# Another interleaving of two batches' instruction streams in a four-layer attention kernel

## The chip, the cores and the metric

One core of a Trainium2 chip runs the whole program. The metric is device time in microseconds, the median of several executions. In the profile PE is TensorE's matmuls, PEld its weight loads, DVE VectorE, ACT ScalarE, POOL GpSimd and SP the engine that issues most of the DMAs.

## What is computed

Four attention layers in a row on x of shape (8, 256, 32, 32), each batch by itself, 1024 positions (T) of 256 channels, all in 32 bits:

- layer 0: 32 latent channels; softmax(theta phi) g, projected by w_o and added to x; then the same with 128 fixed concepts as keys and values
- layer 1: softmax(q k) v with 32 channels in q and k, times gamma, added to x
- layer 2: group norm, one head of 256 channels, projection, added to x
- layer 3: group norm, 8 heads of 32 channels, projection, layer norm over channels, added to x

```
x = L0(x)   # two attentions of 32 latent channels, residuals
x = L1(x)   # softmax(q^T k) v * gamma + x
h = group_norm(x); x = x + proj(softmax(q k^T / 16) v)
h = group_norm(x); x = layer_norm(wo(ctx of 8 heads)) + x
```

## The kernel before

**Front and back.** Each batch b is cut in two. front(b) is layers 0 to 2, back(b) is layer 3. front(b+1) and back(b) run side by side: they use different buffers and different banks of PSUM (0 to 3 and 4 to 7). So the program is front(0), then seven merged rounds, front(b+1) with back(b), then back(7). In back(7) there is no front left, so there the steps of layer 3's first round of four heads are merged with the maxima of the second.

**Slots.** On each engine front and back are Python generators; what one yields between two yields is a slot, some instructions with their semaphore waits. An engine takes its instructions in the order in which they are written, so a waiting slot holds up everything behind it, of the other batch too. The order is written out as run lengths in `ORDER`: counts of slots, alternating, the first count for the second stream (back in "both", maxima in "last"), the next for the first stream:

```python
def turns(part, engine):
    return [first for n, count in enumerate(ORDER[part, engine]) for first in [n % 2 == 1] * count]

def merged(part, engine, first, second):
    for of_first in turns(part, engine):
        next(first if of_first else second)
        yield
```

All seven merged rounds use the same lists. Within front, and within back, the order is fixed by the generators.

**Front on TensorE** (130 slots, F0 to F129). F0 l0_qk projects q and k of layer 0, F1 l0_g the values (line 580). F2 to F9 are eight maxima tiles: each computes 128 rows of scores (line 530), whose maximum VectorE takes (line 1141); two pairs of banks take turns, so tile n waits for the reduction of tile n-2. F10 l0_shift makes a row of the negated maxima (line 537) that ScalarE copies into the stacked operand. F11 to F27 are eight steps, scores (line 544), exp on ScalarE (line 942), weighing (line 596). F28 and F29 l0_lat_sum add up the latents; VectorE divides them and SP sends them through DRAM and back, two DMAs one behind the other; F30 l0_wo projects them (line 617, 32 rows). F31 l0_enc, F32 l0_s2, F33 l0_t2, F34 l0_lat_sum are the concepts' attention, with a maximum m2, a difference d2 and an exp between s2 and t2; F35 is the second l0_wo. F36 to F69 are layer 1 in the same pattern, F36 l1_qk, F37 and F38 l1_v, F39 to F46 maxima, F47 shift, then two chunks of four steps (lines 544, 672), each ended by l1_total (F58, F69, line 690), whose reciprocal VectorE takes (line 1191, released to TensorE for the next chunk). F70 gn2_mean and F71 gn2_var belong to the group norm of layer 2, whose other parts are some fifteen short instructions of VectorE; F72 to F79 are l2_q and l2_k, F80 and F81 l2_v, F82 to F89 maxima, F90 shift, F91 to F128 two chunks (lines 762 to 765, 672), F128 l2_total, F129 l2_proj, to which VectorE adds the residual (l2_res). l2_res starts the next round on both sides.

**Back on TensorE** (253 slots, S0 to S252). S0 gn3_mean, S1 gn3_var, S2 and S3 l3_q, S4 and S5 l3_k, S6 and S7 l3_v (line 519). ScalarE makes a high part of q and k (line 958) and VectorE a low part (line 1136), and SP issues 24 DMAs that stack the parts of four heads into qs and ks (line 390, waiting for q's high parts, then the low, then k's). S8 to S39 are the 32 maxima tiles of four heads; S40 to S43 l3_q and l3_k of the other four heads, S44 to S47 shift, S48 to S129 sixteen steps of four scores and a weighing (lines 544, 857), with two totals (line 869). S130 to S161, S162 to S165 and S166 to S247 are the same for the second four heads, S248 and S249 l3_proj, S250 and S251 l3_var (line 897), and S252 waits for l3_std. In the steps VectorE and GpSimd each add the exps of two heads (lines 1316 and 485), and an exp waits for the add two steps before. At the end of back VectorE takes two reciprocals (rstd, line 1360), each followed by two pairs of products, l3_n and l3_g, and ScalarE adds the last bias (l3_out, line 1075) after each l3_g and takes the second l3_std after the first two l3_out.

VectorE has 85 front and 134 back slots, ScalarE 43 and 160, GpSimd 29 and 28, SP 4 and 15.

Of the kernel before, what the change touches and what calls it, by code (L numbers as in the profile page):

```python
# [58 lines left out]
for _name, _n in (("gn_w2", 2), ("gn_b2", 2), ("bq2", 2), ("bk2", 2), ("bo2", 2), ("gn_w3", 2), ("gn_b3", 2),  # L59
# [11 lines left out]

ORDER = {
# [10 lines left out]
    ("both", "ACT"): (  # L83
        0, 1, 6, 11, 1, 1, 1, 1, 11, 1, 36, 1, 2, 1, 1, 1, 4, 1, 3, 1, 14, 2, 1, 9, 2, 2, 1, 1, 23, 1, 3, 1, 6,
        1, 6, 1, 7, 1, 14, 1, 6, 1, 4, 1, 6, 1, 2,),
    ("last", "ACT"): (
        0, 66,),
    ("both", "DVE"): (
# [3 lines left out]
    ("last", "DVE"): (  # L92
        0, 1, 1, 1, 3, 1, 1, 2, 4, 1, 2, 5, 3, 1, 2, 1, 2, 1, 4, 1, 2, 1, 1, 1, 3, 1, 4,),
    ("both", "POOL"): (
        0, 9, 4, 1, 4, 1, 2, 2, 2, 2, 2, 5, 5, 1, 2, 1, 1, 2, 1, 1, 5, 4,),
    ("last", "POOL"): (
        0, 14,),
    ("both", "SP"): (
# [1320 lines left out]
```

## Time and profile before

| | |
|---|---|
| median of 3 runs | 3459.3 us (3456.09 to 3461.7) |
| the profiled execution | 3459.3 us, span 3457.5 us |
| mean granted clock of TensorE | 0.857 of 2.4 GHz |
| busy: PE, DVE, ACT, POOL | 89%, 58%, 34%, 30% |
| front(0), to 330 us; the seven merged rounds | 406 to 413 us each |
| back(7), from 3193 us | 264.5 us |

The span is that of the profiled execution, from the first to the last instruction. A time in the timeline is counted from its start; "[2.94 <-ACT hb]" behind a row is the idle time of the engine before it and what ended it.

### The profile page before, as it was taken

Reading aid. Unit: us, or ns where it says so; the run is one execution under the profiler, and the core shown is the slowest. Engines: PE = TensorE matmul, PEld = TensorE weight load, DVE = VectorE, ACT = ScalarE, POOL = GpSimd, SP = SyncE. Lnnn points to the kernel's source line nnn. Section 1 sums busy time; section 2 is a strip of 40 time slices with the busy share of each in tenths; the row PEclk is TensorE's granted clock in tenths of the full one; section 3 lists DMA queues with packets and bytes.
Section 4 is the critical chain, followed back from the end, with each engine's and each line's share of the span. In section 5 each row is a group of like instructions: output and inputs, shape, how many; then the busy total and the mean of one; then the engine's idle time right before and its main releaser. Section 6 shows DMA issues by size and latency. Waiting matters only on the chain.

```text
span 3457.5 us, 27670 instructions
## 1 busy us (share of the span) xinstructions
PE 3090.3 (89%) x10884; PEld 1609.0 (47%) x10884; DVE 2004.5 (58%) x1853; ACT 1174.9 (34%) x1736; POOL 1030.6 (30%) x435
## 2 busy tenths in 40 slices
PE   5778998989989898999989899898998989898886
PEld 2344544545445453545435454454545544354432
DVE  2242657555574656647574565746567465655576
ACT  1111251522525233342424325242243423243145
POOL 2002141411605115141233215150161422423044
PEclk7689797986989879898879979798798987899688
DMA  1000101020100201002010110102010020100300
GB/s 53 3 0 25 40 4 37 1 73 7 37 0 1 73 7 37 1 22 55 4 37 1 41 36 7 33 1 73 7 37 1 7 67 6 37 1 25 71 2 13
DMA packets 44803, 84.77 MB, mean 25 GB/s; under 512 B 24160, under 2 KB 24320, under 8 KB 43392
## 3 DMA queue, kind: packets, MB, share of 16 engines
q1 hardware_dynamic: 42496, 74.61, 8.7%
q0 software_dynamic: 2176, 8.39, 0.8%
q8 instruction: 85, 1.39, 0.2%
q14 instruction: 46, 0.38, 0.0%
HBM read 13.76 MB, written 10.49 MB: 7 GB/s over the span
## 4 chain that ended last, share of the span: by engine, by line
PE 68%; DVE 17%; ACT 6%; SPq 4%; issue 2%; POOL 1%; DMA 1%; DVEq 0%; ACTq 0%; POOLq 0%
PE ps L511 14%; PE ps L672 11%; PE ps L544 9%; PE ps L530 7%; DVE nmx_b L1141 6%; PE ps L857 6%; PE ps L765 5%; SPq L390 4%; PE ps L617 3%; PE ps L519 3%; PE ps L537 3%; DVE accb L1316 2%; DVE rden L1191 2%; PE ps L596 2%; PE ps L746 2%
## 5 line engine op out<-in xcount | busy, mean ns | idle before, releaser
L1027 ACT ACTIVATE prb<-ps 128x512 f32<-128x512 f32 x1024 | 556.5, 599 | 542.3 <-PE ps L544 474.5
L1141 DVE TENSOR_REDUCE nmx_b<-ps 128x1 f32<-128x1024 f32 x512 | 605.8, 1216 | 128.7 <-PE ps L530 127.4
L485 POOL TENSOR_TENSOR accb<-accb,prb 128x1024 f32<-128x1024 f32 x192 | 514.1, 2678 | 169.7 <-ACT prb L1027 161.5
L530 PE MATMUL ps<-ks,qs 96*128 96x512 f32 x960 | 457.1, 593 | 84.5 <-DVE nmx_b L1141 70.5
L1316 DVE TENSOR_TENSOR accb<-accb,prb 128x1024 f32<-128x1024 f32 x192 | 360.3, 1877 | 227.3 <-ACT prb L1027 225.0
L672 PE MATMUL ps<-pr,x_in 128*128 128x512 f32 x1024 | 488.5, 612 | 0.0
L485 POOL TENSOR_TENSOR accb<-prb 128x1024 f32<-128x1024 f32 x32 | 98.2, 3068 | 1164.8 <-ACT prb L1027 1111.6
L544 PE MATMUL ps<-qs,ks 97*128 97x512 f32 x960 | 393.9, 480 | 23.9 <-ACT prb L1027 12.1
L530 PEld LDWEIGHTS ps<-ks,qs 96*128 96x128 f32 x960 | 212.2, 259 | 332.3 <-DVE nmx_b L1141 254.9
L544 PEld LDWEIGHTS ps<-qs,ks 97*128 97x128 f32 x960 | 172.5, 195 | 278.6 <-ACT prb L1027 162.2
L942 ACT ACTIVATE pr<-ps 128x1024 f32<-128x1024 f32 x192 | 196.4, 1023 | 302.8 <-PE ps L544 215.5
L672 PEld LDWEIGHTS ps<-pr,x_in 128*128 128x128 f32 x1024 | 201.0, 197 | 194.4 <-issue 173.0
L857 PE MATMUL ps<-prb,vb 128*32 128x512 f32 x2048 | 278.4, 616 | 0.9 <-ACT prb L1027 0.9
L431 POOL TENSOR_TENSOR acc<-acc,pr 128x1024 f32<-128x1024 f32 x80 | 195.6, 2445 | 264.8 <-ACT pr L942 262.6
L511 PE MATMUL ps<-h,w 128*128 128x512 f32 x384 | 206.5, 690 | 40.6 <-DVE h L1195 38.2
L1141 DVE TENSOR_REDUCE nmx_f<-ps 128x1 f32<-128x1024 f32 x192 | 226.6, 1214 | 18.2 <-PE ps L746 13.7
L511 PE MATMUL ps<-hb,w 128*128 128x512 f32 x384 | 196.9, 661 | 24.5 <-ACT hb L951 22.9
L765 PE MATMUL ps<-q2k 128*128 128x512 f32 x768 | 199.7, 396 | 0.0
L431 POOL TENSOR_TENSOR acc<-pr 128x1024 f32<-128x1024 f32 x40 | 94.8, 2370 | 300.3 <-ACT pr L942 300.3
L1191 DVE RECIPROCAL rden<-ps 128x512 f32<-128x512 f32 x32 | 107.4, 3355 | 132.6 <-PE ps L690 131.2
L1323 DVE RECIPROCAL rdenb<-ps 128x512 f32<-128x512 f32 x32 | 107.3, 3354 | 100.5 <-PE ps L869 100.4
L765 PEld LDWEIGHTS ps<-q2k 128*128 128x128 f32 x768 | 146.3, 190 | 37.9 <-issue 6.0
(148 smaller groups left out, 3296.2 us busy)
## 6 DMA issues: line engine op xcount, KB each, us to landing
qs<-part SPq DMA_DIRECT2D x180, 128.0 KB, 2.3
ks<-part SPq DMA_DIRECT2D x180, 128.0 KB, 2.4
x_in<-in_x POOLq DMA_DIRECT2D x8, 1024.0 KB, 5.8
xd<-xm SPq DMA_DIRECT2D x8, 1024.0 KB, 4.6
out<-prb SPq DMA_DIRECT2D x32, 256.0 KB, 2.0
q2k<-part SPq DMA_DIRECT2D x24, 128.0 KB, 2.4
w<-in_weights SPq DMA_DIRECT2D x1, 2592.0 KB, 10.4
latents<-rden SPq DMA_DIRECT2D x16, 128.0 KB, 2.3
```

The costliest lines, as they stand in the source:

```text
L431: pool.tensor_tensor(into[:], pr[:, (s - 1) % 2, :, :] if jg == 1 else into[:], pr[:, s % 2, :, :], ALU.add).then_inc(summed[n].sem, 1)
L485: pool.tensor_tensor(accb[:, 2:4, :], prb[:, (s - 1) % 2, 2:4, :] if j == 1 else accb[:, 2:4, :], prb[:, s % 2, 2:4, :], ALU.add)\
L511: mm = pe.matmul(ps[0:m, bank, :], wcol(name, kt, m0, m), src[:, kt, cols(ic)], start=kt == 0, stop=kt == CH - 1)
L530: mm = pe.matmul(ps[:, bank + jc, :], queries[0:STACK, tile(it)], keys[0:STACK, cols(jc)], start=True, stop=True)
L544: return pe.matmul(ps[:, bank, :], keys[0:ROW + 1, tile(jt)], queries[0:ROW + 1, cols(ic)], start=True, stop=True)
L672: mm = pe.matmul(ps[:, 2 + ch, :], v[:, jt, tile(ch)], pr[:, s % 2, j, :], start=jt == 0, stop=jt == NT - 1)
L765: mm = pe.matmul(ps[:, j, :], kpart[:, kt, keys], qpart[:, kt, cols(ic)], start=False, stop=kt == CH - 1 and kpart is kl2)
L857: mm = pe.matmul(ps[L * g:L * g + L, back0 + 2, :], vb[:, jt, L * (QUAD * u + g):L * (QUAD * u + g + 1)], prb[:, s % 2, g, :], start=jt == ...
L942: act.activation(pr[:, s % 2, :, :], ps[:, 0:2, :], ACT.Exp).then_inc(exped[n].sem, 1)
L1027: act.activation(prb[:, s % 2, g, :], ps[:, turn3[score_use(s, g) % 3], :], ACT.Exp)\
L1141: dve.tensor_reduce(nmx[side][:, head, it:it + 1], ps[:, bank:bank + 2, :], AX.XY, ALU.max, negate=True).then_inc(max_sb[n].sem, 1)
L1316: dve.tensor_tensor(accb[:, 0:2, :], prb[:, (s - 1) % 2, 0:2, :] if j == 1 else accb[:, 0:2, :], prb[:, s % 2, 0:2, :], ALU.add)\
```

## The change

Only the run lengths in `ORDER` change, for TensorE, ScalarE, VectorE and GpSimd in the merged rounds and for TensorE and VectorE in back(7). SP's order, ScalarE's and GpSimd's in back(7), every instruction, wait and buffer stay.

```diff
--- before.py
+++ after.py
@@ -71,28 +71,28 @@
 
 ORDER = {
     ("both", "PE"): (
-        0, 1, 1, 1, 3, 2, 1, 1, 1, 1, 2, 4, 2, 1, 2, 2, 1, 1, 1, 1, 1, 1, 1, 1, 2, 2, 2, 2, 1, 1, 1, 1, 2, 2, 2,
-        2, 1, 1, 2, 1, 2, 1, 6, 1, 2, 1, 1, 1, 3, 1, 1, 1, 7, 1, 3, 1, 3, 1, 6, 1, 4, 1, 2, 1, 3, 1, 6, 1, 1, 1,
-        6, 1, 2, 1, 5, 1, 6, 1, 3, 3, 2, 1, 1, 1, 4, 1, 2, 1, 3, 1, 5, 1, 2, 1, 8, 1, 1, 4, 1, 2, 1, 1, 1, 1, 2,
-        2, 2, 1, 12, 1, 4, 1, 5, 2, 2, 2, 2, 1, 1, 2, 2, 1, 2, 1, 1, 1, 4, 1, 3, 2, 3, 2, 1, 1, 5, 1, 3, 1, 6,
-        1, 3, 1, 1, 2, 2, 1, 1, 1, 2, 1, 4, 1, 4, 3, 1, 1, 2, 1, 6, 1, 1, 1, 2, 1, 1, 1, 4, 1, 1, 2, 9, 1, 1, 1,
-        1, 1, 1, 1, 2, 1, 1, 1, 4, 2, 2, 2, 3, 3, 1, 2, 1, 5,),
+        0, 2, 1, 1, 1, 6, 1, 1, 2, 1, 1, 1, 1, 2, 1, 2, 2, 1, 1, 2, 1, 1, 1, 2, 2, 3, 2, 2, 1, 1, 2, 1, 1, 1, 5,
+        1, 2, 1, 2, 1, 6, 1, 2, 1, 6, 1, 2, 2, 2, 1, 4, 2, 5, 2, 5, 2, 4, 1, 2, 1, 9, 1, 4, 1, 1, 1, 2, 1, 3, 1,
+        5, 1, 7, 1, 1, 1, 4, 1, 4, 2, 2, 1, 8, 1, 4, 2, 2, 2, 2, 1, 2, 1, 1, 1, 2, 3, 11, 1, 4, 1, 6, 6, 2, 2,
+        2, 1, 2, 1, 2, 1, 1, 1, 1, 1, 2, 1, 2, 2, 3, 1, 2, 1, 5, 1, 3, 2, 2, 2, 1, 1, 3, 1, 6, 1, 4, 1, 1, 1, 2,
+        1, 3, 1, 4, 2, 6, 1, 1, 1, 4, 2, 2, 1, 4, 1, 10, 1, 1, 1, 1, 1, 1, 1, 2, 4, 4, 1, 2, 1, 3, 1, 1, 2, 1,
+        1, 3, 5, 1, 1, 1,),
     ("last", "PE"): (
-        0, 12, 1, 2, 2, 6, 1, 5, 1, 4, 1, 9, 2, 2, 2, 2, 1, 8, 1, 7, 2, 1, 1, 2, 1, 5, 2, 5, 1, 5, 2, 2, 1, 3,
-        3, 2, 7,),
+        2, 5, 1, 3, 2, 2, 1, 4, 1, 5, 1, 9, 1, 1, 1, 6, 1, 5, 1, 6, 2, 6, 2, 6, 1, 3, 1, 4, 1, 1, 1, 3, 1, 1, 1,
+        1, 2, 2, 2, 2, 1, 1, 1, 4, 3, 2, 1,),
     ("both", "ACT"): (
-        0, 1, 6, 11, 1, 1, 1, 1, 11, 1, 36, 1, 2, 1, 1, 1, 4, 1, 3, 1, 14, 2, 1, 9, 2, 2, 1, 1, 23, 1, 3, 1, 6,
-        1, 6, 1, 7, 1, 14, 1, 6, 1, 4, 1, 6, 1, 2,),
+        0, 1, 4, 1, 2, 12, 6, 1, 26, 1, 3, 1, 1, 1, 8, 1, 5, 1, 16, 1, 3, 2, 5, 1, 1, 10, 12, 1, 3, 1, 9, 1, 8,
+        1, 13, 1, 14, 1, 1, 1, 9, 1, 6, 1, 5,),
     ("last", "ACT"): (
         0, 66,),
     ("both", "DVE"): (
-        7, 1, 2, 2, 7, 2, 3, 2, 1, 4, 23, 2, 5, 1, 1, 3, 3, 2, 4, 8, 1, 1, 1, 1, 1, 2, 1, 1, 1, 1, 1, 3, 1, 1,
-        9, 2, 1, 1, 7, 1, 1, 2, 2, 1, 2, 1, 2, 1, 2, 1, 1, 1, 2, 2, 2, 2, 2, 2, 1, 1, 1, 1, 1, 1, 2, 2, 2, 1, 2,
-        1, 1, 7, 1, 3, 1, 2, 1, 2, 9, 2, 10, 1, 5, 4, 1, 3,),
+        5, 3, 4, 2, 1, 1, 2, 1, 1, 1, 1, 1, 1, 2, 18, 2, 4, 1, 1, 3, 4, 1, 4, 1, 4, 1, 2, 1, 4, 10, 1, 2, 1, 2,
+        1, 2, 9, 1, 1, 1, 1, 1, 5, 1, 2, 1, 2, 1, 1, 2, 2, 1, 1, 1, 1, 1, 1, 1, 1, 1, 1, 1, 1, 1, 2, 1, 1, 1, 1,
+        1, 1, 1, 1, 4, 2, 3, 3, 1, 1, 1, 2, 2, 2, 1, 2, 7, 11, 1, 2, 1, 8, 1, 1, 1, 1, 1, 4, 4, 1, 1,),
     ("last", "DVE"): (
-        0, 1, 1, 1, 3, 1, 1, 2, 4, 1, 2, 5, 3, 1, 2, 1, 2, 1, 4, 1, 2, 1, 1, 1, 3, 1, 4,),
+        4, 1, 2, 1, 1, 2, 2, 1, 1, 1, 2, 1, 2, 2, 1, 3, 8, 2, 3, 1, 2, 1, 3, 1, 1, 1,),
     ("both", "POOL"): (
-        0, 9, 4, 1, 4, 1, 2, 2, 2, 2, 2, 5, 5, 1, 2, 1, 1, 2, 1, 1, 5, 4,),
+        0, 9, 1, 1, 5, 1, 2, 3, 4, 3, 2, 2, 2, 1, 2, 1, 1, 1, 3, 2, 4, 2, 2, 3,),
     ("last", "POOL"): (
         0, 14,),
     ("both", "SP"): (
```

Expanded, the lists give for TensorE's front slots the number of back slots ahead of them:

| front slot | before | after |
|---|---|---|
| F1 l0_g | 1 | 0 |
| F2 first l0 maximum | 4 | 1 |
| F3 to F8 | 4, 5, 6, 8, 8, 8 | 2 each |
| F9 last l0 maximum | 8 | 3 |
| F10 l0_shift | 10 | 5 |
| F11 to F15 | 12, 12, 13, 14, 15 | 6, 7, 7, 8, 8 |
| F16 | 16 | 10 |
| F27, F28, F29 | 27, 29, 31 | 18, 20, 21 |
| F30 l0_wo | 37 | 26 |
| F31, F32, F33, F34 | 39, 40, 43, 44 | 28, 30, 36, 38 |
| F35 l0_wo | 51 | 44 |
| F36, F37, F38 | 54, 57, 63 | 46, 46, 48 |
| F39 to F46 l1 maxima | 67 to 92 | 52 to 68 |
| F47 l1_shift | 98 | 77 |
| F58 l1_total | 128 | 110 |
| F59, F60, F61 | 129 each | 118, 122, 122 |
| F69 l1_total | 136 | 131 |
| F70, F71 gn2 | 148, 152 | 142, 146 |
| F72 to F77 l2_q, l2_k | 157 to 162 | 152 each |
| F82 to F89 l2 maxima | 171 to 186 | 160 to 171 |
| F90 l2_shift | 192 | 176 |
| F128 l2_total, F129 l2_proj | 253, 253 | 251, 252 |

On VectorE the start of a round is, before: gn3's statistics, mean, dev, l0_qk_lo, dev_sq, var, l0_qk_lo, l0_v, inv, scale, ms, bias, h, two low parts of q, the first l0 maximum. After: the statistics, both l0_qk_lo, l0_v, mean, dev, dev_sq, var, two l0 maxima, inv, one, scale, ms, one, bias, one, h, one, then the first low part. At a round's end, before: rstd, n, g, n, g, rstd, n, g, n, l2_inverse, l2_normed, then l2_res with the last g. After: rstd, n, g, n, l2_inverse, g, l2_normed, rstd, n, g, n, then l2_res with the last g. On ScalarE the last l2 exp stood behind the second l3_std and now stands behind the first.

In back(7), before, twelve slots of the steps stand ahead of the first maximum of the second round on TensorE; after, two maxima stand ahead of the first step, and the last of the 32 maxima stands behind the last step.

## Rows read from the trace of the kernel before

**Rows 1.** The page, part 1: busy time, share of the span, instructions of each engine.
```profile
PE 3090.3 (89%) x10884; PEld 1609.0 (47%) x10884; DVE 2004.5 (58%) x1853; ACT 1174.9 (34%) x1736; POOL 1030.6 (30%) x435
```

**Rows 2.** Two merged rounds by the windows view: busy and count per engine, TensorE's granted clock.
```profile
1562.00:1968.00 406.00, 376.24 (x1360) 196.18 (x1360) 248.15 (x231) 146.81 (x217) 128.16 (x53) 0.88 0.10 25
1968.00:2378.00 410.00, 379.32 (x1361) 199.04 (x1362) 248.97 (x232) 146.82 (x217) 127.84 (x53) 0.87 0.10 25
```

**Rows 3.** One round by stage: length, PE, PEld, DVE, ACT, POOL busy, clock, DMA.
```profile
1968.10:2003.40 35.30, 28.80 (x108) 18.40 (x108) 22.14 (x33) 8.59 (x10) 0.00 (x0) 0.86 0.48 120
2003.40:2034.30 30.90, 30.59 (x98) 15.52 (x98) 22.99 (x20) 11.52 (x11) 15.33 (x7) 0.78 0.00 0
2034.30:2075.40 41.10, 40.01 (x128) 21.82 (x127) 24.14 (x26) 5.62 (x7) 1.43 (x2) 0.71 0.03 7
...
2158.20:2171.70 13.50, 9.93 (x25) 3.80 (x24) 5.71 (x4) 3.55 (x5) 7.98 (x3) 0.75 0.85 188
...
2188.00:2221.00 33.00, 24.04 (x47) 11.56 (x48) 32.76 (x41) 1.50 (x2) 0.00 (x0) 0.55 0.00 0
...
2361.60:2378.20 16.60, 10.98 (x19) 4.41 (x20) 9.93 (x12) 1.44 (x2) 0.65 (x1) 0.79 0.29 95
```

**Rows 4.** TensorE's timeline at a round's start: start, us, line, operation, [idle before].
```profile
1968.12 3.70 PE L511 MATMUL ps<-x_in,w 128*128 128x512 f32 x8 [0.84 <-DVE xm L1290]
1971.80 3.74 PE L580 MATMUL ps<-w,x_in 128*128 128x32 f32 x32
...
1978.67 5.80 PE L511 MATMUL ps<-hb,w 128*128 128x512 f32 x8 [2.94 <-ACT hb L951]
...
1999.44 0.77 PE L530 MATMUL ps<-ks,q2k 96*128 96x512 f32 x2 [1.51 <-DVE nmx_f L1141]
...
2003.45 2.04 PE L530 MATMUL ps<-ks,qs 96*128 96x512 f32 x4 [1.65 <-DMA ks<-part]
```

**Rows 5.** VectorE's timeline in that stretch, and the difference d2 later on.
```profile
1971.98 0.16 DVE L1219 COPY gn_mean_sb<-ps 128x2 f32<-128x2 f32 x1 [1.18 <-PE ps L721]
...
1976.26 0.42 DVE L1254 COPY vg<-ps 128x256 f32<-128x256 f32 x1
...
2065.34 1.23 DVE L1266 TENSOR_TENSOR h<-ps,m 128x1024 f32<-128x1024 f32 x1
```

**Rows 6.** The DMA queue's timeline at a round's start and in back(7), then a landing time.
```profile
1985.23 7.51 SPq L390 DMA_DIRECT2D qs<-part  x12
1992.78 8.80 SPq L390 DMA_DIRECT2D ks<-part  x12
...
3268.96 15.12 SPq L390 DMA_DIRECT2D q2k<-part  x24
...
ks<-part SPq DMA_DIRECT2D x180, 128.0 KB, 2.4
```

**Rows 7.** TensorE's timeline behind the first total of layer 1.
```profile
2162.82 0.73 PE L544 MATMUL ps<-q2k,ks 97*128 97x512 f32 x2 [2.46 <-DVE rden L1191]
2164.66 1.22 PE L544 MATMUL ps<-q2k,ks 97*128 97x512 f32 x2 [1.11 <-ACT pr L942]
2165.68 6.08 PE L672 MATMUL ps<-pr,x_in 128*128 128x512 f32 x8
```

**Rows 8.** The page, part 5: the maxima of layer 3 and a reciprocal.
```profile
L1141 DVE TENSOR_REDUCE nmx_b<-ps 128x1 f32<-128x1024 f32 x512 | 605.8, 1216 | 128.7 <-PE ps L530 127.4
...
L1191 DVE RECIPROCAL rden<-ps 128x512 f32<-128x512 f32 x32 | 107.4, 3355 | 132.6 <-PE ps L690 131.2
```

**Rows 9.** TensorE's timeline at a round's end.
```profile
2361.60 1.13 PE L690 MATMUL ps<-acc,ones 128*128 128x512 f32 x2 [0.39 <-POOL acc L437]
2367.50 9.38 PE L511 MATMUL ps<-h,w 128*128 128x512 f32 x16 [4.77 <-DVE h L1195]
```

**Rows 10.** TensorE's timeline in back(7): the first steps of round 0.
```profile
3278.61 0.96 PE L544 MATMUL ps<-qs,ks 97*128 97x512 f32 x3 [1.11 <-ACT qs L931]
```

**Rows 11.** The instructions of line 1316: duration min/median/max in ns.
```profile
L1316 DVE TENSOR_TENSOR accb<-accb,prb x192: 1207/1696/3236, 463.5 to 3421.6; 128x1024 f32<-128x1024 f32 x192
```

## The prediction

> **What bounds the kernel now.** I read the page's busy table first, then one merged round cut into stages, then TensorE's timeline for its gaps, and VectorE's, ScalarE's and the DMA queue's only around those gaps. TensorE is busy for 3090.3 of 3457.5 us, VectorE for 2004.5 [rows 1]: the kernel is TensorE's, and what can be won or lost is its idle time and the time it runs at 1.2 instead of 2.4 GHz. The run is 330 us of front(0), seven merged rounds of 406 to 413 us and 264.5 us of back(7). I work on the round from 1968.1 to 2378.2 us. Its 410 us hold 379.3 us of TensorE work [rows 2]; the lost time sits in a few places [rows 3]: the start (clock 0.86, then 0.78 and 0.71), 13.5 us around 2158 (9.93 busy, clock 0.75), 33 us around 2188 (24.04 busy, VectorE 32.76: here VectorE is the bound) and the last 16.6 us. The rest is nearly solid at full clock. The same pattern stands in each of the seven rounds.
>
> **What the change does.** No instruction is added or removed; all queues hold the same work in another order. So nothing of the sum comes from operation costs, only from what stands beside what. From the table of slots: the front runs ahead of the back, by 5 to 10 of TensorE's back slots in layer 0, up to 24 in layer 1, up to 17 in layer 2. I place the new order by hand on the durations of the old round, stage by stage, t counted from the start of l0_qk.
>
> **Stage A, start of a round: a loss of 3.5 us.** Before, gn3_mean follows l0_qk at once and VectorE copies the mean at t = 3.9 (1971.98); the projections of hb start at t = 10.55, after a gap of 2.94 us [rows 4, 5]. After, l0_g (3.74 us) stands ahead of gn3_mean on TensorE, and both l0_qk_lo and the copy of l0_g (0.42) ahead of the mean on VectorE: ScalarE's third high part ends at about 6.9, so l0_qk_lo ends at 8.1, l0_v at 8.6, and the mean is copied there instead of at 3.9. Then five layer-0 maxima, 1.21 us each [rows 8], stand between var and the first of layer 3's projections on VectorE: by my placing hb is ready at 17.5, not 10.5. TensorE fills this with seven maxima tiles at VectorE's pace. The second l3_q then ends at about 23.9 and its high part at 24.7, against 17.1 before. From that moment the DMA queue issues 24 stacking transfers, 7.51 + 8.80 us, and the last lands 2.4 us later [rows 6]: 18.3 us from high part to first maximum of layer 3 before (2003.45), so t = 43 after, not 35.3. SP's own order is unchanged, so the two latents transfers behind them are not held. TensorE has work to 37.9 (l3_k, l0_shift, l3_v, three l0 scores, one weighing) and idles about 5 us before that maximum, where it idled 1.65 before. At that point it is 7.7 us late with 3.7 us of front work done early: +4.0.
> The 32 maxima that follow are thinner at first: 12 instead of 21 of them lie between here and F28, and the front steps F16 to F27 run with 1.5 tiles each instead of more; TensorE was at 0.78 of its clock here [rows 3], and the stretch now has 3.4 to 6.8 us less of half-clock time in it. I take back 3.9. But then 18 tiles instead of 11 lie between F28 and F34, and there the chain l0_s2, m2, four maxima, d2, exp, l0_t2 (1.2 + 4.9 + 1.2 us on VectorE and about as much again as the difference for the exp, with the hand-overs some 8.5) [rows 5, 8] has 3.5 us of TensorE work beside it, where before it had the two l3_q projections. That costs 3.4. Sum of A +3.5; bounds 0 (the clock comes back at once) to +6 (it doesn't).
> The second l0_wo (32 rows, at half clock both times) is now followed by two l3_shift groups at half clock instead of three scores: +1 (0 to 1.5).
>
> **Stage C, around l1's first total: a gain of 6.5 us.** Before, layer 3's steps run out here: TensorE waits 2.46 us for the reciprocal, 1.11 us for an exp, and the clock is at half afterwards, so that 6.08 us of weighing would have been about 3.5 [rows 7]. After, eight back slots (4.4 us) stand behind l1_total and four between l1's next score and the one after. Gaps 3.57, clock 3: 6.5. Bounds 3 to 7: VectorE's reciprocal (3.36 us [rows 8]) now also stands ahead of a layer-3 add that gates exps.
>
> **Stage D, the second group norm of layer 2: a loss of 4.4 us.** From l1's second total to l2_q there are 21 layer-3 maxima in both orders. VectorE needs 21 x 1.21 + 3.35 + 1.3 + 1.4 + 2.7 us and small ones = 33 to 34 us, as the trace has it [rows 3, 8]; no change. But before, six maxima were already done by then, beside l1's weighings; after, one. The other five come behind l2_q: ten tiles and eight low parts, two value copies and eight layer-2 maxima now share VectorE, and l2_max and the first l3_shift wait for it (1.5 us by my placing). Placed through to the last l2_max, the stage ends at +92.8 us (85.8, and 7.0 for the 15 back slots that it is still behind), against 94.4 with 6.0 us of l1 work in it that is already done after: +4.4. Bounds 0 to 6.
>
> **Stage E, end of a round: a loss of 1.3 us.** Before, the last wait is 4.77 us for VectorE's reciprocal and normalisation [rows 9]. After, l3_var(1) (1.9 us) falls into that gap, but TensorE then also waits for l3_std(1), which waits for l3_out, which waits for an l3_g that now stands behind l2_inverse; ScalarE loads the square-root table once more (1.28). l2_total to l2_proj becomes 1.07 + 6, not 5.9, with l3_var filled in; then rstd (3.35) and three products stand ahead of l2_res on VectorE, about 1 us beyond the projections. Bounds 0 to 2.5. What hides the rest is only the projection (9.38 us, partly at half clock).
>
> **Tail, back(7): +1 us.** The first two maxima of round 1 now stand ahead of every step of round 0. They need the q2k stacks, issued from 3268.96 for 15.12 us and landing 2.4 us later = 3286.5; the steps started at 3278.61 [rows 6, 10]. So steps start 8 to 9 us late. VectorE was idle for 15 us of this part, and has 39 us of maxima there, so most comes back. Bounds -4 to +8.
>
> **Sum.** 3.5 + 1 - 6.5 + 4.4 + 1.3 = +3.7 us a round, x 7 = 26, + 1 = 27. The profiled run took 3459.3 us (span 3457.5, 1.8 around it), which is also the median of the three. 3459.3 + 27 = 3486.
>
> **Rivals.**
> Faster. The extra front work in stage A is not stopped by the stacks: if TensorE's clock stays up there, q is projected 2 to 3 us sooner, the maximum starts at 39 to 40, A and the wo term come to 0, and the ten tiles of D hide beside l2_q's and l2_k's 13.8 us. Then 1.3 + 1 - 6.5 = -4.2 a round, 3459.3 - 29 = 3430. For it: C's gain is two named gaps, A's and D's losses are my placing. It decides when A and D together cost less than 5.2 us.
> The clock. The 5 us gap before the first layer-3 maximum comes ahead of thin tiles (96 rows) and small matmuls. Before, a gap of 1.65 us, with 1.5 us ahead of it, was followed by half clock until 2017 [rows 3, 4]. If TensorE stays at half clock from there to F28, 12.7 us of work takes 25.4 instead of about 19.5: +6 a round, 3486 + 42 = 3528. The Trainium skill (TensorE: Matmul & The Clock Gate, "What's actually happening") says that the throttled state is the default and activity releases it; by that a longer gap can only make this more likely, the trace agrees for the short one, and no row here shows so long a gap at that place.
> Nothing. VectorE and TensorE hold the same work; the losses and the gain cancel within 7 us: under 1 us a round.
> That the order is not followed can't be: each queue runs in order. The adds of VectorE vary from 1.21 to 3.24 us [rows 11] with what GpSimd does beside them, and shift with the order; they are hidden in stages that TensorE bounds, but blur every term by a us.
>
> **Chances.** Forecast (slower, up to 1.5%) 0.43; the clock rival 0.13; faster 0.32; nothing 0.12. 0.2% is 7 us, about what this measurement can tell. Added bounds of the rounds run from -7 to +13 us, but they hardly fall together; the range for 8 in 10 is 3428 to 3524. The forecast's own is 3468 to 3510.
>
> **What would show it.** In the round's timeline: the first L530 on ks,qs 41 to 45 us after l0_qk (35.3 before) behind a DMA wait of some 5 us; the waits for rden and pr around l1's first total gone; the VectorE-bound stretch still 33 us; l2_total to l2_proj about 7 us with an L897 between; in back(7) a DMA wait of about 8 us ahead of the first q2k maximum. I am wrong if rounds are shorter than 406 us: then most likely the first wait is smaller, or the ten tiles of D cost nothing.

## The result and the profile after

The changed kernel takes 3546.7 us against 3457.9 us (medians of four runs each), a ratio of 1.025 with a 95% interval of 1.023 to 1.027: 89 us slower, where I had forecast 27 and a range that ended at 3524. One of the four runs of the changed kernel was slow, 4355.3 us at a granted clock of 0.62; it is left out of the ratio, and the others took 3543.0 to 3547.9 us. The profiled execution took 3545.2 us, its span is 3543.4. The merged rounds take 420.5 us on average (from one l0_qk to the next, six of them), before 409.1: seven times 11.4 us is 80 of the 89.

The page of the kernel after, part 1 and part 5 (the lines that answer to [rows 1], and those of the maxima's matmuls and VectorE's adds):

```profile
PE 3086.1 (87%) x10884; PEld 1615.2 (46%) x10884; DVE 2085.9 (59%) x1853; ACT 1173.1 (33%) x1736; POOL 1062.8 (30%) x435
...
L530 PE MATMUL ps<-ks,qs 96*128 96x512 f32 x960 | 452.9, 589 | 191.5 <-DMA ks<-part 112.3
L1316 DVE TENSOR_TENSOR accb<-accb,prb 128x1024 f32<-128x1024 f32 x192 | 428.3, 2231 | 200.3 <-ACT prb L1027 196.4
```

TensorE's busy time has not grown (3090.3 before), so over the whole span the loss is idle time. Part 5 already names its releaser: a DMA into ks. The view of TensorE's waits by releaser (us in total, times, longest) makes it exact, first after, then before:

```profile
PE ps L530 <- DMA ks<-part: 112.3, 15, 11.1
```

```profile
PE ps L530 <- DMA ks<-part: 13.1, 9, 7.4
```

99 us more, in 15 waits instead of 9. Some 23 of them stand ahead of the first maximum of layer 3, where I had forecast them (4.1 us a round in the mean of seven, 0.8 before). Where the other 76 are is seen when a round is cut at fixed slots, the same in both kernels: l0_qk (F0), the first score of heads 0 to 3 (S48), the end of their last score (S127), the first maximum of heads 4 to 7 (S130), the first of their shifts (S162), the first total of the end (S247), and the next l0_qk. The windows view of the round that starts at 1968.10 in the kernel before (length, busy us and count of PE, PEld, DVE, ACT, POOL, granted clock, DMA share, GB/s):

```profile
1968.10:2080.60 112.50, 103.33 (x364) 59.39 (x364) 69.90 (x80) 29.59 (x32) 16.76 (x8) 0.79 0.17 42
2080.60:2158.30 77.70, 75.71 (x305) 35.23 (x305) 45.18 (x33) 41.81 (x72) 42.96 (x17) 0.93 0.00 1
2158.30:2176.30 18.00, 14.43 (x42) 5.73 (x41) 9.09 (x6) 4.47 (x6) 9.62 (x4) 0.81 0.79 175
2176.30:2237.10 60.80, 51.84 (x119) 25.58 (x117) 52.65 (x61) 7.25 (x9) 4.24 (x3) 0.72 0.00 0
2237.10:2332.80 95.70, 94.81 (x440) 54.39 (x440) 45.74 (x33) 49.49 (x80) 45.06 (x19) 1.00 0.00 1
2332.80:2377.70 44.90, 38.91 (x106) 18.45 (x102) 26.01 (x20) 14.21 (x19) 9.20 (x5) 0.92 0.14 47
```

The same stretches of the same round in the kernel after:

```profile
2010.30:2146.10 135.80, 124.47 (x413) 69.81 (x413) 75.63 (x87) 31.83 (x34) 16.71 (x8) 0.77 0.15 37
2146.10:2213.10 67.00, 65.71 (x283) 29.27 (x282) 52.27 (x31) 41.33 (x72) 51.36 (x19) 1.00 0.00 1
2213.10:2230.00 16.90, 6.06 (x27) 1.76 (x25) 4.05 (x2) 3.66 (x5) 8.04 (x4) 0.80 0.83 186
2230.00:2300.90 70.90, 60.53 (x155) 32.98 (x155) 56.12 (x65) 7.00 (x10) 0.00 (x0) 0.76 0.00 1
2300.90:2397.20 96.30, 95.65 (x418) 54.86 (x418) 46.49 (x27) 48.58 (x79) 51.24 (x20) 0.95 0.00 1
2397.20:2433.50 36.30, 28.60 (x75) 12.19 (x74) 25.40 (x20) 14.19 (x18) 4.64 (x3) 1.00 0.15 51
```

Length less PE busy is idle time. It grows by 2.2, -0.7, +7.3, +1.4, -0.2 and +1.7 us: 11.6 of the round's 13.6 (this round is the longest of the six). The third stretch has the most of it. It is as long as before (16.9 against 18.0 us), but holds 6.06 us of TensorE work instead of 14.43. The eight us that are missing here were done elsewhere, and the stretch did not become shorter for it. What fixes its length stands on SP and TensorE; the timeline of both in the kernel after:

```profile
2213.10 7.50 SPq L390 DMA_DIRECT2D qs<-part  x12
2220.64 7.57 SPq L390 DMA_DIRECT2D ks<-part  x12
```

```profile
2215.18 1.07 PE L857 MATMUL ps<-prb,vb 128*32 128x512 f32 x8
2216.17 1.98 PE L672 MATMUL ps<-pr,x_in 128*128 128x512 f32 x4
2218.09 1.07 PE L869 MATMUL ps<-accb,ones 128*32 128x512 f32 x8
2229.99 1.22 PE L530 MATMUL ps<-ks,qs 96*128 96x512 f32 x2 [10.84 <-DMA ks<-part]
```

and in the kernel before:

```profile
2158.35 7.50 SPq L390 DMA_DIRECT2D qs<-part  x12
2165.89 7.57 SPq L390 DMA_DIRECT2D ks<-part  x12
```

```profile
2176.29 1.02 PE L530 MATMUL ps<-ks,qs 96*128 96x512 f32 x2
```

qs and ks are one buffer for both groups of four heads. SP may write the second group only when the last of the 64 scores of the first is done (it waits for scored[3]), then issues 24 transfers, 15.1 us, and the last lands about 2 us later: 17 us from the last score to the first maximum, whatever TensorE does meanwhile. Before, layer 1's first total and most of its second chunk (F58 to F64) lay over it, and the first maximum came 2.8 us behind the end of the last issue, without a wait. The new order has all of these ahead of the last score, and only F65, F66 and layer 3's total, 6 us, are left to lie over 17 us of transfers.

The rest of the round and the tail came about as forecast. Their rows after, for the start (answer to [rows 4]), the end of the round ([rows 9]) and back(7) ([rows 10]), on TensorE:

```profile
2053.91 2.04 PE L530 MATMUL ps<-ks,qs 96*128 96x512 f32 x4 [4.96 <-DMA ks<-part]
...
2416.74 1.13 PE L690 MATMUL ps<-acc,ones 128*128 128x512 f32 x2 [0.39 <-POOL acc L437]
2417.70 1.88 PE L897 MATMUL ps<-prb,ones_over_c 128*128 128x512 f32 x4
2423.08 7.13 PE L511 MATMUL ps<-h,w 128*128 128x512 f32 x16 [3.50 <-DVE h L1195]
2433.49 1.10 PE L511 MATMUL ps<-x_in,w 128*128 128x512 f32 x2 [3.27 <-issue]
...
3369.10 2.07 PE L530 MATMUL ps<-q2k 96*128 96x512 f32 x4 [8.34 <-DMA q2k<-part]
```

The first maximum of layer 3 comes 43.6 us after l0_qk behind a wait of 4.96 us (I had said 43 and 5; the mean of the seven rounds is 41.9 and 4.1), l2_total to l2_proj takes 6.3 us (I had said 7, with an L897 between), and back(7) has its wait of 8.3 us. The next l0_qk then waits 3.27 us, where it waited 0.84; I had put about 1 us there.

### The profile page after: what moved, and what is told of

The parts are those of the page before. It is cut to its first block, busy times and chain, and to the rows that moved or that the text cites. A ratio compares the mean times of both kernels' runs of the same rounds, so it can differ in the third digit from the quotient of the medians.

```text
span 3543.4 us, 27671 instructions
## 1 busy us (share of the span) xinstructions
PE 3086.1 (87%) x10884; PEld 1615.2 (46%) x10884; DVE 2085.9 (59%) x1853; ACT 1173.1 (33%) x1736; POOL 1062.8 (30%) x435
## 4 chain that ended last, share of the span: by engine, by line
PE 67%; DVE 16%; SPq 6%; ACT 5%; issue 3%; DMA 2%; POOL 2%; DVEq 0%; ACTq 0%; POOLq 0%
PE ps L511 13%; PE ps L672 11%; PE ps L530 9%; PE ps L544 8%; DVE nmx_b L1141 7%; SPq L390 6%; PE ps L857 6%; PE ps L765 5%; PE ps L519 3%; PE ps L617 3%; PE ps L537 2%; DVE rden L1191 2%; PE ps L596 2%; PE ps L746 1%; DVE nmx_f L1141 1%
## 5 line engine op out<-in xcount | busy, mean ns | idle before, releaser
L530 PE MATMUL ps<-ks,qs 96*128 96x512 f32 x960 | 452.9, 589 | 191.5 <-DMA ks<-part 112.3
L485 POOL TENSOR_TENSOR accb<-accb,prb 128x1024 f32<-128x1024 f32 x192 | 527.7, 2749 | 175.6 <-ACT prb L1027 167.7
L1316 DVE TENSOR_TENSOR accb<-accb,prb 128x1024 f32<-128x1024 f32 x192 | 428.3, 2231 | 200.3 <-ACT prb L1027 196.4
L544 PE MATMUL ps<-qs,ks 97*128 97x512 f32 x960 | 379.9, 471 | 9.8 <-ACT prb L1027 7.7
L511 PE MATMUL ps<-hb,w 128*128 128x512 f32 x384 | 206.0, 691 | 18.9 <-DVE nmx_rb L1147 16.5
L511 PE MATMUL ps<-h,w 128*128 128x512 f32 x384 | 180.4, 626 | 31.7 <-DVE h L1195 29.3
L431 POOL TENSOR_TENSOR acc<-pr 128x1024 f32<-128x1024 f32 x40 | 112.0, 2799 | 185.0 <-ACT pr L942 185.0
```

What stands on the lines that cost most here:

```text
L431: pool.tensor_tensor(into[:], pr[:, (s - 1) % 2, :, :] if jg == 1 else into[:], pr[:, s % 2, :, :], ALU.add).then_inc(summed[n].sem, 1)
L485: pool.tensor_tensor(accb[:, 2:4, :], prb[:, (s - 1) % 2, 2:4, :] if j == 1 else accb[:, 2:4, :], prb[:, s % 2, 2:4, :], ALU.add)\
L511: mm = pe.matmul(ps[0:m, bank, :], wcol(name, kt, m0, m), src[:, kt, cols(ic)], start=kt == 0, stop=kt == CH - 1)
L530: mm = pe.matmul(ps[:, bank + jc, :], queries[0:STACK, tile(it)], keys[0:STACK, cols(jc)], start=True, stop=True)
L544: return pe.matmul(ps[:, bank, :], keys[0:ROW + 1, tile(jt)], queries[0:ROW + 1, cols(ic)], start=True, stop=True)
L1316: dve.tensor_tensor(accb[:, 0:2, :], prb[:, (s - 1) % 2, 0:2, :] if j == 1 else accb[:, 0:2, :], prb[:, s % 2, 0:2, :], ALU.add)\
```

## The experiments

Twelve kernels, compared with the kernel before on the same chip; "round" is the mean time from one l0_qk to the next in the profiled execution, six of them. In the diffs of the order, a line gives a front slot and the number of back slots ahead of it, as in the table above; ORDER's run lengths follow from them.

| kernel | us | ratio to before (95%) | round |
|---|---|---|---|
| after | 3546.7 | 1.025 (1.023 to 1.027) | 420.5 |
| a_stack6 | 3459.4 | 1.001 (1.000 to 1.002) | 409.6 |
| b_stack6 | 3459.9 | 1.001 (1.000 to 1.002) | 408.6 |
| a_chunk | 3513.4 | 1.017 (1.014 to 1.019) | 415.3 |
| a_tail | 3547.1 | 1.026 (1.025 to 1.028) | 421.0 |
| b_mid | 3553.7 | 1.028 (1.027 to 1.030) | 421.7 |
| m_order | 3527.6 | 1.021 (1.019 to 1.022) | 418.9 |
| b_early | 3455.2 | 0.999 (0.998 to 1.000) | 408.6 |
| bm_early | 3493.3 | 1.010 (1.008 to 1.012) | 413.7 |
| c_plain | 3457.1 | 1.001 (1.000 to 1.001) | 408.1 |
| c_early | 3404.3 | 0.986 (0.984 to 0.988) | 401.2 |
| b_start | 3523.0 | 1.020 (1.018 to 1.021) | 417.6 |
| a_early | 3467.8 | 1.003 (1.002 to 1.004) | 409.6 |

**The second stacking cut short, in both orders (a_stack6, b_stack6).** One edit, in the kernel after and in the kernel before:

```diff
                     for r in rows:
-                        for g in range(QUAD):
+                        for g in range(1 if u == 1 and not last else QUAD):
...
```

> The changed kernel, but of the 24 transfers of the second stacking (the q and k rows of heads 4 to 7) only 6 are made in every front; 18 are left out, so the maxima and products of those heads work on rows partly of the heads before. Everything else and both orders stay. Theory 1 (the second stacking is no longer covered: TensorE waits 10.8 us a round for it, because layer 1's second chunk now lies ahead of the last score instead of behind it): the transfers shrink from 15.1 us to under 4 us, the wait of 10.8 goes, 7 rounds give back 76 us: about 3470 us. Theory 2 (the longer round comes from VectorE, which meets more work in the maxima's stretch, and from the clock): the wait only moves to the next release by VectorE, and the time stays above 3520 us.

> Control: the same 18 transfers a front left out of the kernel before. There TensorE had no wait at the second round of maxima, 18.7 us of layer 1 lay over the 15.1 us of transfers. Theory 1: nothing to give back, within 5 us of before (3453 to 3463 us). Theory 2, or a cost of the transfers other than their wait (contention for memory, for example): before gets faster too, by 10 us or more.

Both leave out 18 of the 24 transfers of the second stacking, so the maxima and scores of heads 4 to 7 read rows that are partly those of heads 0 to 3.

The changed order lost its whole disadvantage, 3546.7 to 3459.4 us, 87 us. The waits are 76 of them: the profiled execution, 3469.1 us, is just 76 us below that of the changed kernel. The median is 10 us lower still, and the runs around 3454 us had a granted clock of 0.863 instead of 0.859. The order of before lost nothing and gained nothing. TensorE's waits for ks fell from 112.3 us to this:

```profile
PE ps L532 <- DMA ks<-part: 36.6, 8, 7.4
```

and the third stretch of the round (windows view of a_stack6) from 16.9 us to 6.0, with the same work in it:

```profile
2173.50:2179.50 6.00, 6.00 (x27) 1.76 (x26) 0.00 (x0) 3.67 (x5) 5.86 (x3) 1.00 0.60 131
```

The control shows that it is not memory traffic: 18 transfers fewer a round are worth nothing where other work lies over them. Together the two say what the rest of the change is worth once the transfers are out of the way: 3459.4 against 3459.9 us, nothing.

**Layer 1's second chunk put back (a_chunk).**

```diff
 # kernel after, TensorE
-F59 l1_scored 118   F61 122   F65 128   F69 l1_total 131
+F59 l1_scored 129   F61 129   F65 131   F69 l1_total 136
 # and with it ScalarE F20-F23, VectorE F40-F44, GpSimd F15-F16
```

> The changed kernel with layer 1's second chunk alone put back as it was before: behind the last score of the first four heads, ahead of the second round's first maximum, on all four engines. No operation is left out. Theory 1: the wait of 10.8 us a round goes, the two short waits of the kernel before at layer 1's first total (2.5 and 1.1 us) and what follows them come back, net 50 to 60 us in 7 rounds: 3486 to 3497 us. Theory 2: the chunk's place is worth nothing or was a gain of 6.5 us a round as I forecast, so undoing it costs time: 3546 to 3590 us.

33 us came back, not 50 to 60: the sign of theory 1, but not its size. Its timeline in one of the six rounds that do wait says why:

```profile
3015.60 0.73 PE L544 MATMUL ps<-q2k,ks 97*128 97x512 f32 x2
3017.45 0.73 PE L544 MATMUL ps<-q2k,ks 97*128 97x512 f32 x2 [1.11 <-ACT pr L942]
3018.01 3.60 PE L672 MATMUL ps<-pr,x_in 128*128 128x512 f32 x8
3021.54 1.07 PE L869 MATMUL ps<-accb,ones 128*32 128x512 f32 x8
3022.54 0.73 PE L544 MATMUL ps<-q2k,ks 97*128 97x512 f32 x2
3023.11 3.60 PE L672 MATMUL ps<-pr,x_in 128*128 128x512 f32 x8
3031.45 1.22 PE L530 MATMUL ps<-ks,qs 96*128 96x512 f32 x2 [4.75 <-DMA ks<-part]
```

The weighings that took 6.08 us at half clock before [rows 7] take 3.60 here, the wait for rden is gone (that for pr, 1.11 us, is not), and nearly all of that turns up as a DMA wait of 4.75. In the kernel before, the gaps and the slow clock behind layer 1's first total lay over the transfers too. That is what c_plain tests.

**The parts of the change one by one (b_mid, b_start, m_order, a_tail).** The middle, in the kernel before. It is not quite the middle of the changed order: as the slots ahead of it stay, six of layer 1's maxima (F41 to F46) come one behind the other at 69, where the changed order has them at 57 to 68.

```diff
 # kernel before, TensorE; F41 to F69
-F41 72   F47 l1_shift 98   F58 l1_total 128   F59 129   F69 l1_total 136
+F41 69   F47 l1_shift 77   F58 l1_total 110   F59 118   F69 l1_total 131
 # and with it ScalarE F15-F23, VectorE F31-F42, GpSimd F9-F16
```

> The kernel before with one part of the change alone: from the third of layer 1's maxima to its second total, all four engines have their front slots where the changed order has them (so the second chunk lies ahead of the last score of heads 0 to 3). Start, end and tail of the round stay as before. No operation is left out. Theory 1 (the second stacking sets the pace and this part takes away its cover): TensorE waits 10 to 11 us a round for the stacked keys and gains at most the 6.5 us of gaps and slow clock that I had counted: +4 us a round, 3480 to 3495 us. Theory 2 (this part is the gain that I forecast, and start, end or VectorE ate it): 3457 minus 45 us, 3405 to 3420 us.

98 us slower than before in the same comparison (3455.9): this one part costs as much as the whole change. Windows view of b_mid, second to fourth stretch:

```profile
2130.50:2221.80 91.30, 88.65 (x329) 40.51 (x330) 57.05 (x38) 44.59 (x75) 49.84 (x19) 0.91 0.00 1
2221.80:2238.70 16.90, 6.12 (x27) 1.80 (x25) 4.05 (x2) 3.72 (x5) 8.11 (x4) 0.76 0.84 186
2238.70:2300.60 61.90, 53.20 (x107) 25.52 (x107) 50.24 (x58) 4.94 (x7) 0.00 (x0) 0.65 0.00 0
```

The second stretch grew from 77.7 to 91.3 us, by the front work that moved into it, and the third from which it came is 16.9 us, as ever. The fourth holds 12 matmuls fewer than before (107, 119) and is 1.1 us longer, at a clock of 0.65 instead of 0.72. I had expected +4 a round, 10.8 of wait less 6.5 of gain; it was +12.6. From the first score of heads 0 to 3 to the first of heads 4 to 7, both orders have the same 512 matmuls; in the mean of seven rounds TensorE is idle for 22.3 us there instead of 14.6, and the same matmuls take 157.8 us instead of 151.3. The gaps went, but the clock did not come up as I had counted. The start alone:

```diff
 # kernel before, TensorE; F1 to F35
-F3 l0_max 4   F9 l0_max 8   F28 29   F35 l0_wo 51
+F3 l0_max 2   F9 l0_max 3   F28 20   F35 l0_wo 44
 # and with it ScalarE F1-F13, VectorE F0-F20
```

> The kernel before with the start of the round alone as in the changed order (TensorE's front slots up to layer 0's second output projection, and those of the same work on the other engines). No operation is left out. The trace of the changed kernel has 5.7 us more of TensorE idle up to the first score of heads 0 to 3, with the second stacking cut short 4.3 us. Theory 1 (terms add up): 3 to 6 us a round, 3478 to 3500 us. Theory 2 (the start's cost is given back in the later order): under 1 us a round, up to 3464 us.

+8.5 us a round, 68 us, more than either theory said. The first stretch in b_start:

```profile
1998.40:2126.60 128.20, 115.56 (x373) 64.20 (x373) 71.99 (x84) 29.89 (x32) 16.68 (x8) 0.74 0.15 37
```

3.5 us more idle than before (12.6 against 9.2), and the clock is 0.74 there, against 0.79 before and 0.77 after: TensorE's busy time of the round is 6.6 us more with the same work. What comes behind layer 1's second total, and the tail:

```diff
 # kernel after, TensorE; F70 to F129 and "last" (m_order), "last" alone (a_tail)
-F72 l2_q 152   F90 l2_shift 176   F128 l2_total 251   F129 252
+F72 l2_q 157   F90 l2_shift 192   F128 l2_total 253   F129 253
 # and with it ScalarE F31-F42, VectorE F43-F83, GpSimd F19-F25
```

> The changed kernel with everything after layer 1's second total, to the end of the round, and the tail as before, on all four engines (the wait for the second stacking stays in). No operation is left out. Theory 1: the two stretches behind it cost 6.7 us a round in the trace of the changed kernel (187.4 against 180.7 us from layer 1's second total to layer 2's projection), so 47 us come back, and a wait of 10 to 11 us stays: 3495 to 3510 us. Theory 2 (VectorE's maxima set the pace of this stretch in either order): under 15 us come back, 3530 to 3546 us.

> The changed kernel with the order of the last layer 3 alone (the one with no front beside it) as before. TensorE waited 8.3 us for the stacking ahead of its first q2k maximum; with the old order less of that is open. Theory 1: the tail is worth the 5 us that it grew by: 3539 to 3544 us. Theory 2 (the tail's end is set by VectorE, and the wait is absorbed): within 2 us of the changed kernel.

The end of the round, undone, gave back 19 us, not 47; 3527.6 us lies between the ranges of the two theories. My 6.7 us a round had been read between marks that don't stand for the same work: at layer 1's second total the kernel before has six maxima of heads 4 to 7 done, the kernel after one, and the other five cost 6 us of VectorE on whichever side they fall. The tail gave nothing, although its wait of 8.3 us was gone: from gn3_mean to the end, back(7) took 267.2 us with the tail's old order and 267.5 with the new.

**The stacking made early (b_early, bm_early, a_early).** The columns of q are read block by block: after 8 of the 16 steps the first half is free, and after 12 the first half of k. So the 24 transfers of 128 KB become 48 of 64 KB, 24 of them beside the steps:

```diff
-                if u and not last:
-                    sp.wait_ge(scored[3].sem, scored[3].at(b, QUAD * STEPS3))
+                if u and not last:
+                    for half, steps_done, dst, q_or_k, sem in (
+                            (0, NT, queries, 0, stacked[1]), (0, NT + NT // 2, keys, 1, stacked[1]),
+                            (1, STEPS3, keys, 1, stacked[1]), (1, STEPS3, queries, 0, stacked_rest)):
+                        sp.wait_ge(scored[3].sem, scored[3].at(b, QUAD * steps_done))
...
+                                sp.dma_start(bf32(dst[L * r:L * r + L, g, cols(half)]),
+                                             bf32(part[L * g:L * g + L, src, cols(half)])).then_inc(sem.sem, 16)
...
+                        if early and k == NT // 2:
+                            pe.wait_ge(stacked_rest.sem, stacked_rest.at(b, 16 * 3 * QUAD))
```

> The order of before; the second stacking is made in halves as its columns come free: the first half of the q columns after 8 of the 16 steps, the first half of the k columns after 12, the second halves after the last, the q half last and with a semaphore of its own, which only the fifth maximum waits for. 48 transfers of half the size instead of 24, 12 of them between the last score and the first maximum. No operation is left out. In this order TensorE had other work over the whole stacking, so both theories say within 5 us of before (3452 to 3462 us). What it shows is the time that the queue takes for a half transfer: 0.3 us if the size sets it, 0.63 us if the issue does.

> The order of b_mid with the stacking in halves of b_early. Theory 1: with 12 half transfers (3.8 to 7.5 us and 2.4 us of landing) between the last score and the first maximum instead of 24 whole ones, the wait of 10 to 11 us shrinks to 0 to 3 us, and the gain that I had forecast for layer 1's first total appears: 3 to 6.5 us a round, 3412 to 3436 us, faster than both kernels. Theory 2 (gaps taken out there come back at VectorE or in the clock): 3450 us or more.

> The changed order with the stacking in halves of b_early; no operation is left out. Theory 1: the wait of 10.8 us a round shrinks to 2.9 us, as it did in bm_early, 7.9 us a round: 3485 to 3497 us. Theory 2 (memory or VectorE, not the queue's issues, sets that wait): above 3520 us.

b_early is the kernel before again, as both theories said. Its DMA queue (timeline, then the list of issues with KB each and median us to landing):

```profile
2117.56 7.49 SPq L388 DMA_DIRECT2D qs<-part  x12
...
qs<-part SPq DMA_DIRECT2D x168, 64.0 KB, 2.0
```

12 transfers of 64 KB take 7.49 us to issue, 12 of 128 KB took 7.50: 0.62 us for each, whatever its size. It is the number of transfers between the last score and the first maximum that counts, now 12 instead of 24. So the stretch to the first maximum shrank from 17 to 9 us, and the wait there from 10.8 to 2.9, in a_early and in bm_early. The changed order went from 3546.7 to 3467.8 us without leaving anything out, 79 us where 7.9 a round had made me expect 50 to 60; the order of b_mid went from 3553.7 to 3493.3. But bm_early is still 1% slower than before, where I had expected it to be faster than both kernels: 3412 to 3436 us was missed by 57. The stretch from the first score of heads 0 to 3 to the first of heads 4 to 7, in one round of bm_early and then of b_early:

```profile
1683.40:1853.60 170.20, 156.04 (x513) 75.25 (x513) 113.40 (x101) 60.43 (x94) 58.08 (x22) 0.82 0.08 19
```

```profile
1666.60:1832.70 166.10, 151.24 (x513) 73.94 (x513) 109.11 (x101) 60.67 (x94) 57.16 (x22) 0.85 0.08 19
```

The same matmuls take 4.8 us more at a lower clock, and the idle time is nearly the same (14.2 and 14.9 us): 2.9 us of wait for ks stand where the two gaps were. So moving the chunk costs even where the transfers hardly hold it up, and the gain of 6.5 us did not appear. Why the clock is lower in this order was not separated.

**One of the gaps taken out, with the chunk left where it was (c_plain, c_early).** Of the two waits behind layer 1's first total (2.46 and 1.11 us [rows 7]) the first can be taken out without moving the chunk:

```diff
 # kernel before, TensorE, GpSimd, VectorE
-F57 l1_weighed 120   F58 l1_total 128      F13 l1_folded 12     F37 l1_inverse 72
+F57 l1_weighed 119   F58 l1_total 124      F13 l1_folded 10     F37 l1_inverse 71
```

c_early has this and the stacking in halves.

> The order of before with layer 1's first total and what it needs moved up a few slots: on TensorE four scores of heads 0 to 3 earlier, the fold of its sums on GpSimd two additions earlier, its reciprocal on VectorE one addition earlier. It is to take out the two waits behind that total (2.5 and 1.1 us) without moving the second chunk: the very gaps that I had counted as 6.5 us a round. No operation is left out. Theory 1 (these gaps lie over the second stacking, 15.1 us of issues and 2.4 of landing, so they cost nothing): at most 0.9 us a round, within 7 us of before, 3449 to 3459 us, and a wait for the stacked keys takes their place. Theory 2 (the gaps are on the path): 3.5 to 5 us a round, 3420 to 3432 us.

> The order of c_plain with the stacking in halves of b_early, so that only 12 transfers (some 9 us with their landing) lie between the last score and the first maximum. Theory 1: now the same gaps are on the path, and taking them out pays: 2 to 5 us a round, 3420 to 3442 us, faster than both kernels. Theory 2 (VectorE's chain of 32 maxima and the end of the round set the pace whatever lies ahead): within 5 us of before.

This pair decides what the gaps were worth. In c_plain the wait for rden is gone (that for pr stays, 1.11 us) and the clock of the stretch is 0.95 instead of 0.81; its timeline and its third stretch:

```profile
2161.93 3.60 PE L672 MATMUL ps<-pr,x_in 128*128 128x512 f32 x8
2169.24 1.22 PE L530 MATMUL ps<-ks,qs 96*128 96x512 f32 x2 [3.71 <-DMA ks<-part]
```

```profile
2152.30:2169.20 16.90, 11.18 (x39) 4.17 (x38) 10.21 (x8) 4.47 (x6) 9.90 (x4) 0.95 0.83 186
```

3457.1 us: nothing gained, a DMA wait stands where the gap was. The same edit in c_early:

```profile
2134.55 3.60 PE L681 MATMUL ps<-pr,x_in 128*128 128x512 f32 x8
2137.58 1.03 PE L539 MATMUL ps<-ks,qs 96*128 96x512 f32 x2
```

```profile
2124.90:2137.60 12.70, 10.65 (x40) 4.21 (x39) 7.82 (x6) 4.48 (x6) 9.30 (x4) 1.00 0.40 94
```

The stretch is 12.7 us, the first maximum doesn't wait, and the kernel takes 3404.3 us: 1.4% less than before, 4% less than after. Either edit alone (c_plain, b_early) is worth nothing that can be told; together they are worth 7.9 us a round, more than the 2 to 5 that I had expected. In the mean of seven rounds 5.2 us of them are this stretch (12.6 against 17.9), 1.4 the first one, 0.8 the maxima's, and 0.5 the way from l2_proj to the next l0_qk.

## Why the prediction was wrong

**Stage C is the step that failed.** I had counted "a gain of 6.5 us" for the gaps and the slow clock around layer 1's first total. All three observations were right for the changed kernel: both waits vanished and the clock came up (1.00 in the stretch ahead of the last score). But they lay between the last score of heads 0 to 3 and the first maximum of heads 4 to 7, a stretch that the second stacking holds at 17 us. Before, it was 17.9 us long in the mean of seven rounds, so 0.9 us was all that could be had there (c_plain: 17.6, and no gain). I knew the length of that chain, 15.1 us of issues and the landing, and used it for back(7) and, at 18.3 us, for the round's start; I did not place it at the third spot where it occurs, although SP's code has the wait for scored[3] and a stage of [rows 3] shows a DMA share of 0.85. What the moved chunk had been hiding was never priced: 10.8 us a round of wait, 76 us in seven rounds, which a_stack6 takes out. With it the term is -6.5 + 10.8 = +4.3 a round instead of -6.5. a_chunk bears that out: putting the chunk back gives 33 us, 4.8 a round.

**The other steps:**
- Stage A, +3.5, and the wo term, +1: in a_chunk, which has the new start and the old place of the chunk, l0_qk to the last score of heads 0 to 3 takes 4.7 us longer than before (194.4 against 189.7, mean of seven rounds), 1 us of which is layer 1's first total, now ahead of that score. So in the changed order the size is about as I had it. Alone, in b_start, the part costs 8.5, beyond my bounds.
- Stages D and E, +4.4 and +1.3: the VectorE-bound stretch is unchanged (33.5 us between layer 1's second total and l2_q, 34.2 before), as I had said, but the five maxima behind it cost less than my placing. Undoing both stages and the tail made the rounds 1.6 us shorter (420.5 to 418.9) and the kernel 19 us faster, 2.7 a round if all of it is theirs, where I had 5.7.
- Tail, +1: the wait of 8.3 us is there, and its removal is worth 0.
- a_stack6, where no transfer holds the third stretch, is 0.5 us a round above before, where my sum had +3.7: most of that difference is the over-sized D and E. With 4.5 for A and wo, +4.3 for C and 1.6 to 2.7 for D and E the sum is 10.4 to 11.5, and 11.4 were measured.

**The rivals.** The clock rival was priced at 3528 and is nearest in size, but its mechanism did not come: behind the wait of 4.96 us the granted clock was 0.50 for 4 us (from 2054.0), 0.82 for the next 4, and then 1.00, while behind the 1.65 us of before it was 0.50 for 12 us (from 2003.4) and 0.79 for the next 4. The longer wait had the shorter stretch of half clock behind it, and so it was in all seven rounds; that a longer gap can only make half clock more likely, as I had drawn for this place, is not borne out. The faster rival's sum keeps 1 us for wo that its own text sets to 0. The range ended at 3524 because none of the rivals had a wait that takes the place of the gaps in stage C.

**What stays open.** The parts do not add up: the start alone costs 68 us and the middle alone 98, but both together (m_order) 72, and with the end 89. The second stretch takes 67.0 us at a clock of 1.00 in the changed order and in m_order, and 91.3 at 0.91 in b_mid. b_mid's six maxima in a row, and front work that the new start does earlier, may be part of it; that was not separated. So the terms above hold for the changed order alone, and what sets the clock in the other orders is open.

## What to carry to other kernels

An order moves two things, the work and the cover it gave. For each transfer chain that waits for a last reader (a reused buffer), mark where it starts and lands, and ask what lies over it in the new order. Here a gap that lay inside such a chain was free: its removal paid only together with a shorter chain (c_plain, c_early). And compare stretches only between marks at which both orders have done the same work.

## What the runs showed of the hardware

- A transfer on SP's queue costs 0.62 us to issue for 64 KB and for 128 KB (7.49 and 7.50 us for 12); only the landing differs, 2.0 and 2.4 us. With half the bytes in each transfer, issued at the same pace, the DMA share of the third stretch is half (0.40 in c_early, 0.83 in c_plain). The Trainium skill (Perfetto Trace Analysis, "What "DMA-bound" means") lists the issuing engine's sequencer as a bound of its own, whose profiled window is the generation of descriptors and not the movement of data; the equal 7.5 us for half the bytes agree.
- Splitting transfers did not cost time here (b_early, 3455.2 us against 3455.9) although it doubled the issues of a round's second stacking to 48; 24 of them were issued beside the steps, where SP had nothing else to issue.
- A faster clock was worth nothing inside such a stretch: 0.81 in the kernel before and 0.95 in c_plain end in the same time (3455.3 and 3457.1 us).
